# Half of a mask's conversion moved to GpSimd, a quarter of the score adds moved into PSUM, in a graph attention layer

## The edit

- Of the 16 mask items of a block, GpSimd does every other one (n even) with `min(adj, 1)`, ScalarE the others with `Sign(adj)`; the mask is now 0 or 1. Block 0 is all GpSimd's.
- In three of four steps VectorE adds the scores as before. In every fourth, ScalarE writes `relu(a + b)` into the PSUM buffer, the mask's matmuls add to it there, and the exponential reads PSUM.
- A row without a neighbour was handled by a matmul that opened the block's sums (`fdiag`); now VectorE adds `flag * musum` when it takes the sums out of PSUM (`save_acc`, before on ScalarE).
- The inverse root of the rows' norms, 14 small GpSimd operations, is now 10 small VectorE operations at steps 24 to 33.
- GpSimd's order in a block is new: masks 1 to 4, weighting, masks 5 to 15, the diagonal of the next block, the output rows of the block before, mask 0 of the block after next.

The new lines of the core (lines taken out can be seen in the kernel above):

```diff
+    G4, DS = 4, 3
+    MAX_AT = [1, 4, 8, 12, 16, 20, 24, 28, 32, 36, 40, 44, 48, 51, 53, 56]
+    SIGN_AT = {1: 1, 3: 9, 5: 17, 7: 25, 9: 33, 11: 41, 13: 48, 15: 53}
     STATS_AT = 57
+    SAVE_AT, SQUARE_AT, TANH_AT = 8, 18, 40
+    DEN_AT, SEED_AT, ROOT_AT, NORM_AT, GAIN_AT = 10, 22, 24, 36, 46
...
+        def sums_of(r, parity):
+            c = parity * 1024 + (r // 2) * 512 + (r % 2) * DV
+            return acc[:, c:c + DV]
+        def d_upto(g):
+            return g // G4 * DS + min(g % G4, DS)
+        def a_upto(g):
+            return g // G4
+        def by_act(b, n):
+            return b > 0 and n % 2 == 1
+        def wait_mask(engine, b, n):
+            if by_act(b, n):
+                engine.wait_ge(signs_act, (b - 1) * 8 + n // 2 + 1)
+            elif b > 0:
+                engine.wait_ge(signs, 16 + (b - 1) * 8 + n // 2 + 1)
+            else:
+                engine.wait_ge(signs, n + 1)
+        def wait_item(engine, b, n):
+            k, r = n // R, n % R
+            engine.wait_ge(adj_in[r], b * (16 * NQ) + 16 * (k + 1))
+            if b > 1 or (b == 1 and k > 0):
+                engine.wait_ge(masked, d_upto((b - 1) * ST + SQ * k))
+                engine.wait_ge(summed, a_upto((b - 1) * ST + SQ * k))
+            if b != 0 and r <= 1 and k <= 1:
+                engine.wait_ge(rowmax, b * (R * NQ))
...
+            def load_item(b, k, r):
+                n = b * NQ + k - 1
+                if n >= 0:
+                    wait_mask(sp, n // NQ, n % NQ * R + r)
                 q = (k + NQ - 1) % NQ
                 sp.dma_start(adj_sb[:, r, :], adj[b * BLK + r * P:b * BLK + r * P + P, q * QW:q * QW + QW]
                              ).then_inc(adj_in[r], 16)
             for r in range(R):
+                load_item(0, 0, r)
+            for k in range(1, 3):
+                for r in range(R):
+                    load_item(0, k, r)
...
+            def mask(b, n):
+                if by_act(b, n):
+                    return
+                wait_item(pool, b, n)
+                G.tensor_scalar(signs_of(ORDER[n // R], n % R, b % 2), adj_sb[:, n % R, :], 1.0, None, ALU.min
+                                ).then_inc(signs, 1)
+            def diagonals(b):
+                pool.wait_ge(d_ok, b + 1)
+                if b > 1:
+                    pool.wait_ge(masked, d_upto((b - 1) * ST))
+                    pool.wait_ge(summed, a_upto((b - 1) * ST))
                 half_of = diag[:, b % 2 * BLK:b % 2 * BLK + BLK].rearrange("p (r c) -> p r c", c=P)
                 G.tensor_tensor(half_of, over_tiles(identb[:, :]), over_rows(rs[:, 4, :]), ALU.mult
                                 ).then_inc(diag_ok, 1)
             def weighted(done):
                 G.tensor_tensor(vb[:, :, :], acc_sb[:, :, 0:D], over_rows(fs[:, 0, :]), ALU.mult
                                 ).then_inc(vb_ok, 1)
+            def finish(done):
                 pool.wait_ge(gain_ok, done)
                 if done != 1:
                     pool.wait_ge(out_ok, 16 * (done - 1))
+                G.tensor_tensor(ob[:, :, :], vb[:, :, :], over_rows(fs[:, 10, :]), ALU.mult).then_inc(pool_c, 1)
+                pool.wait_ge(pool_c, 2 + done)
...
+            for n in range(8):
+                mask(0, n)
+            pool.wait_ge(mx_ok, 1)
+            G.partition_all_reduce(mxg[:, 0:3], mx[:, 0:3], P, RMAX).then_inc(mxg_ok, 1)
+            for n in range(8, NQ * R):
+                mask(0, n)
+            mask(1, 0)
+            diagonals(0)
+            for b in range(NB):
+                if b + 1 < NB:
+                    for n in range(1, R + 1):
+                        mask(b + 1, n)
+                if b > 0:
+                    weighted(b)
+                if b + 1 < NB:
+                    for n in range(R + 1, NQ * R):
+                        mask(b + 1, n)
+                    diagonals(b + 1)
+                if b > 0:
+                    finish(b)
+                if b + 2 < NB:
+                    mask(b + 2, 0)
+            weighted(NB)
+            finish(NB)
...
+            def score(g):
+                b, j = g // ST, g % ST
+                if j < G4:
+                    act.wait_ge(a8_in, b * 16 + 16)
+                if g >= G4:
+                    act.wait_ge(exp_ok, g - G4 + 1)
+                else:
+                    act.wait_ge(bits_ok, 1)
+                nc.scalar.activation(mb[g % G4][:, :], a8row[:, b % 2 * BLK:b % 2 * BLK + BLK], ACT.Relu,
+                                     bias=rbias[:, j:j + 1]).then_inc(score_ok, 1)
             def exp_step(b, j):
+                g = b * ST + j
+                if j % G4 < DS:
+                    act.wait_ge(t_ok, d_upto(g + 1))
+                    source, offset = t_sb[:, j % G4, :], bias[:, j:j + 1]
+                else:
+                    act.wait_ge(summed, a_upto(g + 1))
+                    source, offset = mb[j % G4][:, :], pbias[:, j:j + 1]
+                if g >= 4:
+                    act.wait_ge(pv_ok, g - 3)
+                nc.scalar.activation(p_sb[:, j % 4, :], source, ACT.Exp, bias=offset).then_inc(exp_ok, 1)
+            def sign(b, n):
+                wait_item(act, b, n)
+                nc.scalar.activation(signs_of(ORDER[n // R], n % R, b % 2), adj_sb[:, n % R, :], ACT.Sign
+                                     ).then_inc(signs_act, 1)
...
+            def act_block(b):
                 for j in range(ST):
+                    for n in SIGN_AT:
+                        if SIGN_AT[n] == j and b + 1 < NB:
+                            sign(b + 1, n)
+                    if b > 0 and j == SQUARE_AT:
                         squares(b)
+                    if b > 0 and j == TANH_AT:
                         tanh(b)
                     exp_step(b, j)
+                    g = b * ST + j
+                    if j % G4 == 0 and b + j > 0:
+                        score(g + DS)
...
             def step(b, j):
+                g = b * ST + j
+                dve.wait_ge(masked, d_upto(g + 1))
+                if g >= G4:
+                    dve.wait_ge(exp_ok, g - G4 + 1)
+                V.scalar_tensor_tensor(t_sb[:, j % G4, :], a8row[:, b % 2 * BLK:b % 2 * BLK + BLK], nb8[:, j:j + 1],
+                                       mb[j % G4][:, :], ALU.max, ALU.add).then_inc(t_ok, 1)
+            def save_acc(done):
+                b = done - 1
+                dve.wait_ge(pv_ok, done * ST)
+                dve.wait_ge(flag_ok, done)
+                dve.wait_ge(vb_ok, done)
+                for r in range(R):
+                    last = V.scalar_tensor_tensor(acc_sb[:, r, :], musum[:, :], flag[:, b % 2, r:r + 1],
+                                                  sums_of(r, b % 2), ALU.mult, ALU.add)
+                last.then_inc(acc_out, 1)
             def fin_den(done):
+                dve.wait_ge(acc_out, done)
                 V.reciprocal(fs[:, 0, :], acc_sb[:, :, D]).then_inc(rden_ok, 1)
...
+            def fin_root(stage):
+                after(links[0])
+                if stage == 9:
+                    counted(V.tensor_tensor(fs[:, 5, :], x2, y, ALU.mult))
+                elif stage % 3 == 0:
+                    counted(V.tensor_tensor(w, y, y, ALU.mult))
+                elif stage % 3 == 1:
+                    counted(V.scalar_tensor_tensor(w, w, -0.5, x2, ALU.mult, ALU.mult))
+                else:
+                    counted(V.scalar_tensor_tensor(y, w, 1.5, y, ALU.add, ALU.mult))
...
+            def dve_block(b):
+                items, finish = b + 1 < NB, b > 0
                 for j in range(ST):
                     if j == 0:
                         dve.wait_ge(a8_in, b * 16 + 16)
+                    if j % G4 < DS:
+                        step(b, j)
                     if items and j in MAX_AT:
+                        n = MAX_AT.index(j)
+                        wait_mask(dve, b + 1, n)
+                        dve.wait_ge(rowmax, (b + 1) * (R * NQ) + n)
+                        row_max(n // R, n % R, (b + 1) % 2)
+                    if finish and j == SAVE_AT:
+                        save_acc(b)
                     if finish and j == DEN_AT:
                         fin_den(b)
                     if finish and j in (SEED_AT, SEED_AT + 1):
+                        fin_seed(b, j - SEED_AT)
+                    if finish and ROOT_AT <= j < ROOT_AT + 10:
+                        fin_root(j - ROOT_AT)
                     if finish and j == NORM_AT:
                         fin_norm(b)
                     if finish and j == GAIN_AT:
                         fin_gain(b)
                     if items and STATS_AT <= j < STATS_AT + 3:
+                        row_stats(b + 1, j - STATS_AT)
...
+            def mask_step(g):
+                b, j = g // ST, g % ST
+                alone = j % G4 < DS
+                if j == 0:
+                    pe.wait_ge(diag_ok, b + 1)
+                if not alone:
+                    pe.wait_ge(score_ok, a_upto(g + 1))
```

(109 more changed lines are left out.)

190 lines of the change are left out of this document (39 added, 151 removed).

## What the kernel has to compute

```
# x: (8192, 128) f32, adj: (8192, 8192) int32 of 0 and 1, a: (256, 1) f32
h = relu(layernorm(x))
x_tan = arctanh(norm(h)) * h / norm(h)            # norms clipped to 1e-7 .. 1 - 1e-7
e = leaky_relu(x_tan @ a[:128] + (x_tan @ a[128:]).T, 0.2)
scores = where(adj > 0, e, -9e15)
att = softmax(scores, axis=1)
y = att @ x_tan                                    # a row without a neighbour: the mean of x_tan
y = tanh(norm(y)) * y / norm(y)                    # then scaled back to a norm of 0.999 at most
out = x + y
```

## Where the time went without the edit

| | before |
|---|---|
| median of three runs | 1380.57 us (1380.51 to 1380.87) |
| the profiled execution: its time, its span | 1381.31 us, 1379.5 us |
| PE busy | 1299.3 us (94%) |
| PEld busy | 1263.1 us (92%) |
| DVE busy | 1310.5 us (95%) |
| ACT busy | 1226.1 us (89%) |
| POOL busy | 221.4 us (16%) |
| ACT exponential of a step | 1024 of 715 ns |
| ACT signs of an item | 256 of 1990 ns |
| DMA | 283.12 MB read, 208 GB/s over the span, queue busy 57.7% |

### Its profile

The page is one execution under the profiler, slowest core; times in us unless marked ns, Lnnn a source line. Parts: engine busy times, 40 slices in busy tenths (PEclk is TensorE's granted clock), DMA queues, the critical chain, the costliest instruction groups (busy, mean ns, idle before and its releaser), DMA issues. The chain is left out here.

```text
span 1379.5 us, 32360 instructions
## 1 busy us (share of the span) xinstructions
PE 1299.3 (94%) x12738; PEld 1263.1 (92%) x12738; DVE 1310.5 (95%) x1952; ACT 1226.1 (89%) x1565; POOL 221.4 (16%) x318
## 2 busy tenths in 40 slices
PE   7759999999999999999999999999999999999996
PEld 7659999999989999998999999998999999899996
DVE  8899999999999999999999999999999999999763
ACT  5789899898989989898998989898998989899663
POOL 0000003021211202121210212121030212112011
PEclk9969999999999999999999999999999999999998
DMA  7686755766665566565666566666556666665000
GB/s 244 234 356 215 256 186 191 261 215 237 215 237 207 184 263 233 217 228 212 224 223 224 212 234 228 222 218 248 197 198 254 219 232 218 234 215 176 2 2 24
DMA packets 65560, 289.44 MB, mean 210 GB/s; under 512 B 5440, under 2 KB 30080, under 8 KB 32640
## 3 DMA queue, kind: packets, MB, share of 16 engines
q1 hardware_dynamic: 65408, 287.38, 57.7%
HBM read 283.12 MB, written 4.24 MB: 208 GB/s over the span
## 5 line engine op out<-in xcount | busy, mean ns | idle before, releaser
L765 PE MATMUL acc<-v,p_sb 128*128 128x129 f32 x8192 | 1137.2, 282 | 7.8 <-ACT p_sb L385 7.8
L765 PEld LDWEIGHTS acc<-v,p_sb 128*128 128x128 f32 x8192 | 994.9, 192 | 10.6 <-ACT p_sb L385 10.6
L385 ACT ACTIVATE p_sb<-t_sb,bias 128x512 f32<-128x512 f32 x1024 | 689.2, 715 | 97.5 <-DVE t_sb L619 60.9
L619 DVE SCALAR_TENSOR_TENSOR t_sb<-a8row,nb,mb 128x512 f32<-128x512 f32 x1024 | 709.8, 741 | 39.4 <-PE mb L751 28.1
L584 DVE CUSTOM_DVE_ANT_0 junk<-s_sb,brow 128x2048 bf16<-128x2048 bf16 x248 | 566.2, 2283 | 0.3 <-DMA brow<-b_rows_dram 0.3
L377 ACT ACTIVATE s_sb<-adj_sb,half 128x2048 bf16<-128x2048 int32 x256 | 509.6, 1990 | 21.5 <-PE mb L751 11.2
L751 PE MATMUL mb<-diag,s_sb 128*128 128x128 bf16 x4096 | 397.2, 220 | 30.8 <-DVE t_sb L619 22.3
L751 PEld LDWEIGHTS mb<-diag,s_sb 128*128 128x128 bf16 x4096 | 306.9, 98 | 60.7 <-DVE t_sb L619 43.0
L343 POOL TENSOR_TENSOR ob<-vb,fs 128x512 f32<-128x512 f32 x16 | 16.7, 1042 | 313.1 <-DVE fs L647 313.1
L313 POOL TENSOR_TENSOR diag<-identb,rs 128x512 bf16<-128x512 bf16 x16 | 16.7, 1041 | 304.8 <-DVE rs L612 304.8
L321 POOL TENSOR_TENSOR vb<-acc_sb,fs 128x512 f32<-128x512 f32 x16 | 16.7, 1042 | 252.4 <-DVE fs L624 252.4
(11 more groups left out here) (101 smaller groups left out, 265.7 us busy)
## 6 DMA issues: line engine op xcount, KB each, us to landing
adj_sb<-in_adj_dram SPq DMA_DIRECT2D x256, 1024.0 KB, 4.8
v<-in_x_dram SPq DMA_DIRECT2D x8, 512.0 KB, 7.2
a8row<-a_rows_dram SPq DMA_DIRECT2D x16, 256.0 KB, 5.1
xb<-in_x_dram SPq DMA_DIRECT2D x16, 256.0 KB, 3.4
out_dram<-ob SPq DMA_DIRECT2D x16, 256.0 KB, 2.2
brow<-b_rows_dram SPq DMA_DIRECT2D x4, 512.0 KB, 6.6
avec<-in_att_dram SPq DMA_DIRECT2D x2, 0.5 KB, 3.5
a_rows_dram<-tr_a SPq DMA_DIRECT2D x1, 32.0 KB, 3.8
```

Source lines behind the costliest of these rows:

```text
L385: nc.scalar.activation(p_sb[:, j % 4, :], t_sb[:, j % 4, :], ACT.Exp, bias=bias[:, j:j + 1]).then_inc(exp_ok, 1)
L619: V.scalar_tensor_tensor(t_sb[:, j % 4, :], a8row[:, b % 2 * BLK:b % 2 * BLK + BLK], nb8[:, j:j + 1], mb[j % 4][:, :], ALU.max, ALU.add).t ...
L765: last = T.matmul(sums_of(r, parity), p_sb[:, j % 4, r * P:(r + 1) * P], v[:, j, :], start=False, stop=True, skip_group_check=True)
```

## A guess before measuring

The prediction took TensorE's 75.7 us per block as the bound; waits of 4.5 and 1.5 made about 81.7, 33 us more in 13 blocks, and with the prologue and a slightly shorter tail 1415 us, range 1345 to 1455.

## On the chip

The edit cost 44.8% of the run time.

The changed kernel takes 1998.25 us (median of 4 runs, 1996.59 to 2006.66) against 1380.68 us for the kernel before on the same chips: a ratio of 1.4485, 95% interval 1.4444 to 1.4527. It is 618 us slower.

What follows compares the result with a forecast made beforehand.

Steps and rivals of the forecast that it cites:

- The floor: Every block: VectorE and ScalarE fall to about 72 us, so TensorE's 75.7 us per block becomes the bound.
- new waits: Per block: two waits, for mask loads behind the store and for clamps, add 4.5 and 1.5 us to 75.7.
- the 3.5 us of gain: Per block: the most the change could save with TensorE as bound, 3.5 us, 52 us in 15 blocks.
- The clamp's cost: GpSimd's masks: a clamp of 2048 elements costs between 2 and 4.2 us (four times 1.04).
- The three places in a block: Where a clamp must await the old quarter's masks, just as VectorE wants its result: another 1 to 3 us per block.
- The shutting out of clamps and row maxima: GpSimd's clamps and VectorE's row maxima exclude each other; in the prologue that may add 8 us.
- The late loads: Block start: mask loads queue behind the output rows' store, losing 4 to 5 us in each of 13 blocks.
- The other way: Four-deep buffers hide the waits, blocks take 76.5 us and the time is 1348 us; chance of faster 0.24.

## Afterwards

### Why the prediction was right in direction and wrong in size

The prediction said slower, at 1415 us, with a range to 1455, from blocks of 81.7 us: a floor of 75.7 and 6 us of new waits. It is 1998 us, with blocks of 117.4. The direction was right; the length of GpSimd's clamp (`min(adj, 1)` over one mask item), and what it does to VectorE, was not.

**The main cause** is the length of GpSimd's clamp. It takes 5.36 us for an item of 2048 columns, it can start only when the old quarter of the mask has been used, and VectorE needs its result at once; while VectorE waits, ScalarE and TensorE run dry behind it. With the clamp cut to 128 of 2048 columns from block 2 on (the rest left unconverted), all else as in the changed kernel, the time fell from 1998 to 1591 us and a block from 117.4 to 88.8. That is 28.6 of the 38.1 us that a block had lost, and it counts both VectorE's wait for the clamp and the row maxima that the clamp holds up. With the output rows written earlier as well, a block took 80.2 us, 1 us more than before the change.

**The floor** was said to be TensorE's 75.7 us per block, with VectorE and ScalarE below it. For VectorE the sum, 72 us, was about right, and for ScalarE it was too high: in the kernel with the short clamp and the output rows written earlier, TensorE was busy for 75.9, VectorE for 72.5 and ScalarE for 66.7 us of a block of 80.2. But the block did not reach the floor: 80.2 us, no better than the 79.2 of before. TensorE waited there for some 3.3 us per block for adds and 1.0 for exponentials, and VectorE for 6 us for clamps of 0.52. What a block would take with no wait for a clamp at all was not tried, so it is not shown that the 3.5 us of gain were ever to be had.

**The clamp's cost** was put at 2 to 4.2 us, from a GpSimd operation of 512 elements with two inputs that took 1.04. The upper bound was too low: 5.36 us. The broadcast product was no bound for an int32 to bf16 clamp, whatever the number of its inputs. This is the first of the terms that were mis-sized, and the waits for clamps grew with it.

**The three places in a block**, where a clamp can begin only as VectorE wants its result, were found, but given 1 to 3 us per block in all. In the block that was read VectorE waits 6.4 to 6.8 us at each of them, and 10.5 at the start of the block (where the late load has a part). This wait is the term that was furthest off, and the prediction gave no working for it. Four-deep buffers may hide a short clamp, but a clamp of 5.36 us followed by a row maximum of 5.71 is 11 us, and the buffers hold about four steps of 1.18, less than 5 us. TensorE stood still for up to 9 us at a time, and afterwards its granted clock was lower for some microseconds: 8 product matmuls took 2.03 us after such a pause and 1.11 later, the mean granted clock over eight blocks was 0.84 against 1.00 before. TensorE was busy for 85.8 us of a block, against 75.9 in the kernel with short clamps and early output rows, whose granted clock was 1.00: the same matmuls took some 10 us more. How much of this lower level (1.2 in place of 2.4 GHz) is in the loss was not separated.

**The shutting out of clamps and row maxima** was named, but put down as 8 us in the prologue only, and at nothing in the blocks, without a reason. It is 8.4 us in every block, as a kernel whose row operation reads one input instead of two showed (it leaves out the product with the row vector): no row operation was then longer than 2.29 us beside the same clamps, and the time fell by 150 us, 20 of them in the prologue. Letting the second clamp of a quarter wait for the row maximum did not help much (1966.6 us): the delayed clamps held up what VectorE did next, a later row maximum (4.72 us in place of 2.28) or a small operation (3.18 in place of 0.16). The prologue, where all clamps of block 0 stand, became 59 us longer rather than 8.

**The late loads** behind the store, which the prediction took for the largest new cost (4 to 5 us per block), are there, but behind the clamp: writing the output rows earlier gained 2.8 us per block beside full clamps and 8.5 beside short ones (88.8 to 80.2). A cost that hides behind a larger one shows its size only when that one is gone.

**The other way**, buffers that hide the waits and 76.5 us per block, did not happen in any run.

### What to carry to other kernels

Before work is moved to an idle engine, measure one such operation there, in its own shape and types, and ask how long after its inputs are released the result is wanted: the mean load of the engine says nothing about this (GpSimd was busy for 42% of the span and held up everything). An engine whose operations hold up those of the engine that it is to relieve, as the clamps did the row maxima (5.71 us in place of 2.28), is relief only where its operations fit in the gaps between those of the other. And when two waits end at about the same place, remove both in one run as well as each alone; the gains do not add.

### What the runs showed of the hardware

A GpSimd clamp of int32 to bf16 took 0.52 us for 128 columns and 5.36 for 2048, that is 2.5 ns per column (4.84 us over 1920 columns) on 128 partitions. ScalarE turned such an item into signs in 1.90 us, and a VectorE operation over 2048 columns of bf16 took 2.28.

Clamp and row maximum hold each other up. Clamps in the prologue of the changed kernel, which run without a pause until about 132 us, then VectorE's row maxima beside them (the lines of 0.08 us that read a maximum out are not shown):

```profile
85.64 46.76 POOL L343 TENSOR_SCALAR s_sb<-adj_sb 128x2048 bf16<-128x2048 int32 x8 [6.83 <-issue]
91.11 2.27 DVE L602 CUSTOM_DVE_ANT_0 junk<-s_sb,brow 128x2048 bf16<-128x2048 bf16 x1
93.32 5.70 DVE L602 CUSTOM_DVE_ANT_0 p_sb<-s_sb,brow 128x2048 bf16<-128x2048 bf16 x1
98.95 5.70 DVE L602 CUSTOM_DVE_ANT_0 junk<-s_sb,brow 128x2048 bf16<-128x2048 bf16 x1
...
127.12 5.70 DVE L602 CUSTOM_DVE_ANT_0 p_sb<-s_sb,brow 128x2048 bf16<-128x2048 bf16 x1
132.75 2.28 DVE L602 CUSTOM_DVE_ANT_0 junk<-s_sb,brow 128x2048 bf16<-128x2048 bf16 x1
```

A row maximum of 2.28 us takes 5.70 while clamps run, and is back at 2.28 when they end. It is not held for a whole clamp, though. From 93.32 to 132.75 us seven row maxima follow each other every 5.63 us, beside the last seven of the eight clamps, where a clamp of 5.36 and a row maximum of 2.28 one after the other would take 7.64. Each is 3.4 us longer than alone, and a small operation of VectorE with two inputs, 0.15 us elsewhere, took 3.57 us when it met a clamp near its start:

```profile
150.69 5.35 POOL L343 TENSOR_SCALAR s_sb<-adj_sb 128x2048 bf16<-128x2048 int32 x1 [18.29 <-DVE pm L602]
150.77 3.57 DVE L623 SCALAR_TENSOR_TENSOR rs<-rs,st 128x4 f32<-128x4 f32 x1
```

So as an estimate from these rows a clamp holds up such operations for the first 3.5 us or so of its 5.36. The other way round, a clamp that met a row maximum took up to 7.56 us, longer by about one row maximum. It depends on what VectorE's operation reads: the add of a step, with one input in SBUF and one in PSUM, took 750 ns at most in the changed kernel as in the one before, and a reduction with one input was never held in 256. The Trainium skill, "SBUF — State Buffer", section "Who interferes with whom", says that a VectorE instruction with two SBUF inputs contends with a GpSimd instruction that reads SBUF, and that the port pair they share is an exclusive lock. The trace agrees that the two contend (5.70 against 2.28 us), but the hold is shorter than the clamp's record, as said.

One input is no safe sign, though. Small scalar operations of VectorE in the prologue took longer as well, beside eight clamps that ran from 21.54 to 64.25 us, in the same kernel:

```profile
21.56 5.37 DVE L517 TENSOR_SCALAR st<-st 128x8 f32<-128x8 f32 x1
26.96 5.42 DVE L521 TENSOR_SCALAR v<-v,st 128x128 f32<-128x128 f32 x2
```

Before, these took 0.17 us, and 0.48 for the two. The same section of the Trainium skill names the scalar operation among those that can take the shared pair in a two-port mode; the 5.37 us fit that, and no run here changed that operation alone. By their lengths in the trace, these small operations and their repetitions beside the next clamps account for some 30 us of the prologue's growth from 97 to 156 us, and seven row maxima that are 3.4 us longer for 24; only the latter were taken away in a run, which made the prologue 20 us shorter.
